# A gated cross-attention and expert block: the first K/V product, zero matmuls and the last stages put in another order

### What does this kernel compute?

```
x = x + tanh(g_xattn) * attention(layernorm(x), ctx)     # 32 batches of 64 rows, width 512
x = x + tanh(g_ffn)   * experts(layernorm(x))

attention: kv = concat(ctx, latents) along the sequence
           q = rms_norm(latents @ Wq)   # 32 heads of 128
           k = rms_norm(kv @ Wk)        # 8 heads of 128
           v = kv @ Wv
           out = softmax(q k^T / sqrt(128)) v @ Wo
experts:   pre_e = h @ w1[e] + b1[e];  act = tanh, gelu, silu
           sum of the two chosen experts: gate_e * (act_e @ w2[e] + b2[e])
```

### What does the change do?

PE now multiplies zeros (a work tile that VectorE clears first, `s_zero`) 11 times before the first transposition, 3 times after the second, and 6 times after the first query projection. The transposition of the second cell's rows moves from before `project_kv(1)` to between the two halves. VectorE computes the second cell's statistics between the low parts of the weight pieces, and GpSimd computes its reciprocal root before the low parts of pieces 4 and 6 and not after them. On ScalarE's DMA queue the first context rows are issued after the four small parameter loads. After the last iteration the up projections, their activations and splits each stand earlier.

```
 gpsimd:
             ln_power(0)
-            for n in range(0, FIRST, 2):
-                first_low(n)
+            first_low(0)
+            first_low(2)
             ln_power(1)
+            first_low(4)
+            first_low(6)
 scalar:
             act_e.dma_start(ident, consts[:, 0:P]).then_inc(s_cst, 16)
-            act_e.dma_start(y[:, CELLS, :], c_rows[:, 0, :]).then_inc(c_in[0], 16)
             for k, a in enumerate((g_xattn, g_ffn)):
...
+            act_e.dma_start(y[:, CELLS, :], c_rows[:, 0, :]).then_inc(c_in[0], 16)
             act_e.dma_start(y[:, 1, :], x_rows[:, 1, :]).then_inc(x_in[1], 16)
...
             late_high(4)
+            expert_act(0, 0, 0)
             o_high(NUNIT - 2)
             late_high(5)
-            expert_act(0, 0, 0)
+            expert_act(0, 0, 1)
             p_high(NUNIT - 1)
             late_high(6)
             late_high(7)
             o_high(NUNIT - 1)
-            expert_act(0, 0, 1)
 vector:
+            V.memset(sq_all, 0.0).then_inc(s_zero, 1)
             first_ln(0)
             first_piece_low(1)
             first_low(0, 1)
             first_piece_low(3)
             first_low(0, 0)
+            dve.wait_ge(x_in[1], 16)
+            ln_stats(1, y[:, 1, :])
             first_piece_low(5)
+            ln_apply(1, y[:, 1, :], first_xn[1])
             first_piece_low(7)
...
-            first_ln(1)
             first_low(1, 1)
...
-            late_low(1)
             o_low(NUNIT - 3)
             p_low(NUNIT - 2)
+            late_low(1)
...
             normalise(NUNIT - 1)
+            split_act(0, 0, 0)
             add_y(NUNIT - 3, CELLS + 1)
             o_low(NUNIT - 2)
             late_low(5)
-            split_act(0, 0, 0)
+            split_act(0, 0, 1)
             p_low(NUNIT - 1)
             add_y(NUNIT - 2, CELLS + 2)
+            o_low(NUNIT - 1)
             late_low(7)
-            o_low(NUNIT - 1)
-            split_act(0, 0, 1)
 tensor, first iteration:
-                    if start and s == 0:
-                        pe.wait_ge(xn_set, 2)
-                        turn_into(first_bank[1][1], first_xn[1], lat_t)
...
+                    if start and s == 0:
+                        keep_busy(6)
...
                         project_kv(1, par, s)
+                        if start and s == 0:
+                            pe.wait_ge(xn_set, 2)
+                            turn_into(first_bank[1][1], first_xn[1], lat_t)
                         wait(pe, kT_set, it * CELLS + s)
                         project_kv(0, par, s).then_inc(kv_done, 1)
...
+            def keep_busy(n):
+                for _ in range(n):
+                    mm(ps_o[:, 0:P], sq_all[:, 0:P], sq_all[:, P:2 * P], start=True, stop=True)
+
+            pe.wait_ge(s_zero, 1)
+            keep_busy(11)
             pe.wait_ge(s_cst, 16)
             pe.wait_ge(xn_set, 1)
             turn_into(first_bank[1][0], first_xn[0], lat_t)
             pe.wait_ge(c_in[0], 16)
             turn_into(first_bank[0][0], y[:, CELLS, :], ctx_t)
+            keep_busy(3)
             iterations(pe, iteration)
 tensor, after the last iteration:
             turn_q(N - 1)
+            pe.wait_ge(lat_lo, NIT + CELLS)
+            up(0, 0, 0)
             pe.wait_ge(w_lo_set, FIRST_LO + NIT * TURNS - 4)
             project_o(N - 4, 4)
             weigh_v(N - 3, 5)
             turn_p(N - 2)
             scores(N - 1, 7)
+            up(0, 0, 1)
             project_o(N - 3, 5)
             weigh_v(N - 2, 6)
-            pe.wait_ge(lat_lo, NIT + CELLS)
-            up(0, 0, 0)
+            up(0, 0, 2)
             turn_p(N - 1)
             project_o(N - 2, 6)
             weigh_v(N - 1, 7)
-            up(0, 0, 1)
             project_o(N - 1, 7)
-            up(0, 0, 2)
```

More of the change, by code:

```diff
@@ L138, in flamingo_block @@
         kv_all = ps_kv[:, :].rearrange("p (b k h d) -> p k b h d", b=NB, k=2, h=2)
-        s_cst, s_par, s_tanh, s_prod, s_kw, s_init = (sem(n) for n in ("ident_in", "params_in", "tanh_ready", "wprod", "kw_ready", "half_set"))
+        s_cst, s_par, s_tanh, s_prod, s_kw, s_init, s_zero = (sem(n) for n in ("ident_in", "params_in", "tanh_ready", "wprod", "kw_ready", "half_set", "zero_set"))
         s_masks, first_lo = sem("masks_in"), sem("first_lo_odd")
```

### What did one profiled run look like?

How to read it: one execution, slowest core, us unless ns; L and a number is a source line. 1 busy time by engine, 2 the same in 40 slices (tenths; PEclk the granted TensorE clock), 3 DMA queues, 4 the chain that set the end, 5 groups by cost and what they waited for, 6 DMA issues and landing times.

```text
span 1714.6 us, 27236 instructions
## 1 busy us (share of the span) xinstructions
PE 1696.3 (99%) x9048; PEld 1447.5 (84%) x9048; DVE 1048.2 (61%) x2145; ACT 826.8 (48%) x2573; POOL 627.3 (37%) x554
## 2 busy tenths in 40 slices
PE   7999999999999999999999999999999999999999
PEld 5888888888888888888888888888888888888887
DVE  5665555656556565556565656565656667787783
ACT  4654555554646454646464545454555555222221
POOL 3444434353435353535343535344444544000000
PEclk9999999999999999999999999999999999999999
DMA  4321213121413131314131312121221223010000
GB/s 135 117 75 52 83 43 92 43 85 38 141 37 98 37 98 37 99 38 135 42 93 37 94 41 86 56 68 55 56 63 52 75 74 105 1 49 28 23 25 25
DMA packets 69982, 112.76 MB, mean 66 GB/s; under 512 B 7456, under 2 KB 24096, under 8 KB 69920
## 3 DMA queue, kind: packets, MB, share of 16 engines
q1 hardware_dynamic: 68912, 111.38, 21.4%
q10 hardware_dynamic: 1008, 0.59, 0.1%
HBM read 105.66 MB, written 6.29 MB: 65 GB/s over the span
## 4 chain that ended last, share of the span: by engine, by line
PE 94%; DVE 3%; ACT 1%; DMA 1%; POOL 1%; issue 0%; SPq 0%
PE ps_kv L1008 10%; PE ps_kv L1010 10%; PE ps_kv L1009 9%; PE ps_y L1008 7%; PE ps_y L1010 7%; PE ps_y L1009 7%; PE ps_s L1067 6%; PE ps_q L1008 6%; PE ps_q L1010 6%; PE ps_q L1009 5%; PE ps_tq L1022 3%; PE ps_tp L1049 3%; PE ps_o L1010 2%; PE ps_o L1009 2%; PE ps_o L1008 2%; PE ps_kv L1036 2%
## 5 line engine op out<-in xcount | busy, mean ns | idle before, releaser
L402 POOL TENSOR_TENSOR w_lo<-raw,w_hi 128x512 fp32r<-128x512 f32 x320 | 404.8, 1291 | 2.5 <-ACT w_hi L452 2.5
L397 POOL TENSOR_TENSOR ssq<-ssq,half 128x4 f32<-128x4 f32 x128 | 129.0, 1008 | 679.8 <-DVE ssq L668 679.8
L489 ACT ACTIVATE work<-ps_s,nmax 128x128 f32<-128x128 f32 x512 | 181.4, 366 | 208.5 <-DVE nmax L706 208.5
L1008 PE MATMUL ps_kv<-w_hi,kvt_hi 128*128 128x512 f32 x640 | 259.9, 406 | 0.7 <-DVE work L688 0.6
L1010 PE MATMUL ps_kv<-w_hi,kvt_lo 128*128 128x512 f32 x640 | 251.6, 393 | 0.0
L1009 PE MATMUL ps_kv<-w_lo,kvt_hi 128*128 128x512 f32 x640 | 250.2, 391 | 0.0
L1008 PE MATMUL ps_y<-w_hi,parts 128*128 128x512 f32 x512 | 208.4, 407 | 1.6 <-DVE parts L683 1.6
L1010 PE MATMUL ps_y<-w_hi,parts 128*128 128x512 f32 x512 | 200.6, 392 | 0.0
L1009 PE MATMUL ps_y<-w_lo,parts 128*128 128x512 f32 x512 | 199.9, 390 | 0.0
L481 ACT ACTIVATE work<-ps_kv 128x128 f32<-128x128 f32 x256 | 67.4, 278 | 250.6 <-PE ps_kv L1010 250.6
L452 ACT ACTIVATE w_hi<-raw 128x512 fp32r<-128x512 f32 x320 | 181.0, 633 | 6.5 <-DMA raw<-in_L_xattn_Wq 3.4
(11 more groups left out here) (212 smaller groups left out, 3600.5 us busy)
## 6 DMA issues: line engine op xcount, KB each, us to landing
raw<-in_L_xattn_Wq SPq DMA_DIRECT2D x128, 256.0 KB, 3.1
raw<-in_L_xattn_Wo SPq DMA_DIRECT2D x128, 256.0 KB, 2.8
raw<-in_L_xattn_Wk SPq DMA_DIRECT2D x30, 256.0 KB, 3.0
raw<-in_L_xattn_Wv SPq DMA_DIRECT2D x30, 256.0 KB, 2.9
raw<-in_L_ffn_w SPq DMA_DIRECT2D x24, 256.0 KB, 2.9
out<-y SPq DMA_DIRECT2D x16, 256.0 KB, 2.0
rows<-in_x SPq DMA_DIRECT2D x12, 256.0 KB, 3.1
rows<-in_ctx SPq DMA_DIRECT2D x12, 256.0 KB, 3.7
```

The costliest lines, as they stand in the source:

```text
L397: pow_ = lambda out, a, n: nc.gpsimd.tensor_tensor(out, a, half[:, 0:n], ALU.pow)
L402: nc.gpsimd.tensor_tensor(piece_home(w_lo, it, j), raw_piece(it, j), as_fp32(piece_home(w_hi, it, j)), ALU.subtract).then_inc(w_lo_set, 1)
L489: last = nc.scalar.activation(prob[:, r, :], ps_s[:, r * HD:(r + 1) * HD], ACT.Exp, bias=nmax[:, r:r + 1], accum_out=rsum[:, r:r + 1])
L1008: mm(out, a_hi_, b_hi_, start=k == 0, stop=False)
```

### How fast was the old version?

| what | before |
|---|---|
| time, median of 3 runs | 1714.88 us (1714.54 to 1715.02) |
| profiled execution, its time / its span | 1716.35 us / 1714.6 us |
| PE busy | 1696.3 us (99%) |
| VectorE (DVE) busy | 1048.2 us (61%) |
| ScalarE (ACT) busy | 826.8 us (48%) |
| GpSimd (POOL) busy | 627.3 us (37%) |
| waits of PE for VectorE rows at the start | 6.8 us and 4.7 us |
| chain that ended last | PE 94%, DVE 3%, ACT 1%, DMA 1%, POOL 1% |

### What was predicted before the run?

PE was taken to bound the kernel, with waits for other engines at the start. Sum: 1714.9 + 0.3 (later rows) + 1.5 (clock) - 0.3 (end) = 1716.4 us; range 1712.5 to 1720.5.

### Did it help?

Change in run time: +0.22%.

The changed kernel takes 1718.63 us (1718.02 to 1720.52, 15 runs) against 1714.98 us (1714.51 to 1715.64, 15 runs): 3.65 us more, ratio 1.0022, 95% interval 1.0015 to 1.0029. The profiled execution of before took 1716.35 us, 1.37 us above its median, and that of after 1718.67 us, so the two traces show 2.3 us of the 3.65.

What follows compares the result with a forecast made beforehand.

Steps and rivals of the forecast that it cites:

- The gain at the product is not kept: Start: second cell's transposition ends at 20.5 us against 20.2, so PE loses 0.3 us in place of a gain of 4.
- When the product starts: First K/V product: after statistics (about 1.5 us), root (0.57) and two low parts of 1.27, near 17.2 us, not 20.2.
- The pause lets the clock fall: After the K/V product: PE waits from 23.2 to about 28.1 us; half speed costs up to 2.4 us, put at 1.5.
- The end: After the last iteration: moved up projections can remove 1.6 us of waits, last output projection waits about 1.3; net -0.3.
- The forecast's way to a faster kernel: Clock holds through both pauses, low parts done by 16.0 us: chain ends 0.9 us earlier, attention's end gives 1.6; 1712.4 us.

### Why was the prediction right?

The forecast was 1716.4 us, between 1712.5 and 1720.5: 1.5 us slower. Measured were 1718.63 us against 1714.98, so 3.65 us slower. The steps came as forecast, and two of them were sized too small. The time stands just outside the outcome that was called likeliest (within 0.2%, chance 0.62): the ratio is 1.0022.

- **Main cause.** The change moved the transposition of the second cell's normalized rows from in front of the first K/V product to between its halves. ScalarE and VectorE do their work on the first queries and on the third cell only behind that transposition, and this chain (a high and a low part, squares, root, scaling, statistics, normalization) is what PE waits for next. With the transposition alone put back in front, the rest of the change kept, the kernel took 1713.51 us, 5.12 us less, the third cell's rows were transposed at 25.17 us and not at 29.28, PE's wait for them fell from 4.5 to 1.0 us, and the clock did not fall. The rest of the change is no clear gain or loss: 1713.51 us against 1714.86 for the kernel before, ratio 0.9984 to 1.0003.
- **"The gain at the product is not kept": right.** The product's wait of 4.65 us went away, and a wait of 4.49 us appeared behind the product. The chain from the second cell's transposition to the third cell's rows took 7.6 us before (20.18 to 27.78) and after (21.60 to 29.22).
- **When the product starts was mis-sized.** The forecast added up VectorE's statistics, GpSimd's root and GpSimd's two low parts, and came to 17.2 us; the product started at 18.15. It waited for VectorE, whose scaling of the second cell's rows and last low part the sum left out. After the change this scaling stood beside GpSimd's low parts (14.85 to 17.55 us) and took 1.51 us, and the last low part behind it took 1.75 us, to 18.10. Before, these two took 0.55 us, with GpSimd idle, and 1.12 us:

```profile
14.84 1.12 DVE L806 TENSOR_TENSOR w_lo<-work,w_hi 128x512 fp32r<-128x512 f32 x1 [0.62 <-ACT w_hi L456]
...
18.47 0.55 DVE L644 TENSOR_SCALAR rows<-y,mean,rstd 128x512 f32<-128x512 f32 x1 [0.68 <-POOL rstd L397]
```

  So the third cell's rows were transposed 1.45 us later than before (29.28 against 27.83), and not 0.3; 0.95 us of these 1.15 us is the later start of the product. No run takes the scaling away alone, so its share is read from the trace. The profiled execution of before had itself started late: in the kernel before with only its end reordered, whose profiled execution (1714.58 us) lies at its median, they were transposed at 27.19 us. Against that start the delay is 2.1 us.
- **"The pause lets the clock fall": right.** The granted clock went to 0.50, the lower of the two levels (1.2 and 2.4 GHz), while PE stood without a matmul from 24.8 to 29.28 us, and was back by 35 us. The work from the third cell's transposition to the next K/V product took 7.10 us instead of 4.49. With 18 matmuls of no use in the pause the clock stayed at 1.00, that work took 4.50 us, and the kernel took 1717.1 us. The forecast put 1.5 us on this, out of up to 2.4; that was small for the 2.6 us seen, of which about 0.5 us was given back by the second iteration (against the kernel with only its end reordered the lag was 4.76 us at the next K/V product and 4.21 us there; what gave it back is not shown). The Trainium skill, TensorE: Matmul & The Clock Gate, Part 1, says that the lower clock is the default and that activity lifts it; these traces agree.
- **The end: right in kind.** Moving the up projections took away two waits of 1.6 us together and brought one of 1.4, for the last output projection. By the traces the end gave 0.6 us; the moved end alone gave 0.33 us (1714.53 against 1714.86), within the runs' spread. The forecast had 0.3.
- **The sum.** Against the usual start, 2.1 us of later rows and 2.6 of clock, less 0.5 given back, are the 4.2 us by which the second iteration lags (76.67 against 72.46 us); less 0.3 to 0.6 at the end, that is 3.6 to 3.9 us, where 3.65 was measured.

The forecast's way to a faster kernel needed a clock that holds and low parts done by 16.0 us; the clock fell and the last low part ended at 18.10 us. The zero multiplications are not a part of the loss: without them the kernel took 1720.89 us, 2.3 us more by the medians, with runs that overlap.

### What carries over to other kernels?

Before a small step is moved behind a long product, look at who else waits for it: here a transposition of 0.4 us on PE was the first link of a 7.6 us chain on three other engines that PE needs again. A wait that vanishes at one place is won only if the next wait of PE does not take it back. And a pause on PE is to be priced with the clock behind it: the 4.5 us pause cost 2.6 us more in the work that followed, and filling it with matmuls of no use made the kernel 1.5 us faster.

### What did the runs show of the hardware?

- A scaling of 128x512 fp32 values on VectorE (`TENSOR_SCALAR`, L646, before the change L644) took 0.55 us with GpSimd idle, and 1.47 to 1.58 us where GpSimd began to subtract a 128x512 piece within 0.1 us of its start; each of the six traces has both. Where GpSimd began 0.2 to 0.3 us after the scaling (the first rows before the change, and with the end alone), the scaling kept its 0.55 us and the subtraction took 1.46 and 1.40 us and not 1.27. The Trainium skill, SBUF — State Buffer, section "SBUF: two separate sides", says that VectorE and GpSimd share one pair of ports, which one of them holds at a time for a whole instruction; these traces agree. In the changed kernel the scaling, which stands between two low parts of VectorE, so delayed the second of them.
- The order of loads on one queue showed even for tiny ones: with the first context rows issued behind four small loads (each 0.5 KB), they came 7.2 us after their issue and not 4.6, and PE waited 2.6 us for them at 10.4 us. In the changed kernel the chain that ended last, as the profile follows it back, begins with this load and runs over VectorE's first context low part (11.72 us) and the statistics to the last low part:

```profile
3.12 7.23 DMA y<-in_ctx
...
16.42 1.68 DVE w_lo L808
```

  VectorE stood idle for 0.69 us in front of that context low part, so the load's new place can have cost up to 0.7 us of the product's start. That is an estimate; no run moves the load alone.
- The first 11 zero multiplications kept PE busy from 1.47 to 6.53 us, yet the first query product ran at half clock from 11.9 to about 14.2 us, behind the wait for the context rows (granted clock 0.50 from 11 to 13 us; matmuls 0.63 us long, then 0.39). Without any zeros it did so from 11.4 to about 13.7 us:

```profile
12.48 0.63 PE L1014 MATMUL ps_q<-w_lo,kvt_hi 128*128 128x512 f32 x1
...
14.77 0.40 PE L1014 MATMUL ps_q<-w_lo,kvt_hi 128*128 128x512 f32 x1
```

- Two executions of the same start differ by 0.6 to 1.3 us: with the start of before, the third cell's transposition stood at 27.83 us in one execution and at 27.19 in another, and with the changed start at 29.28 and 30.61. A single pair of profiles can hide a third of a difference of this size (here 1.3 of 3.65 us).
